# Scatter stage of a graph network: scan coefficients in PSUM, shared PSUM banks, counts ahead of the transposes

### What is the reference?

```python
gate = silu(edge_attr @ F1W + F1b) @ F2W + F2b
ei = emb[atom_z[src]]; ej = emb[atom_z[dst]]
gate = gate + (ei * (ej @ adapt)).sum(-1, keepdims=True)
mj = node_mult[dst]
msg = gate * h[dst] * (cw * mj)[:, None]
agg = segment_sum(msg, src, num_segments=N)
...
for i in range(4):
    score = (Q[src] * K[dst]).sum(-1) + 0.1 * (edge_attr * Q[src][:, :40]).sum(-1) + logm[dst]
    alpha = segment_softmax(score, src)
    aggi = segment_sum(alpha[:, None] * (h[dst] @ Wm[i]), src)
    ...
```

### What was edited?

The destination scan's coefficients `cfd`, two SBUF buffers, become one tile in PSUM (bank 6 on); ScalarE writes it once the scan of the tile before is done. To make room, the transposed edge attributes and the hidden layer share one bank, and the transposed one-hots share one with the gate product; the transposes now wait for `gate_used` of the tile before. The count matmuls come ahead of the transposes. The high one-hot gets one more column (NB is 49, NBE is 50), which the matmuls and the product leave out.

```diff
+                NBE = NB + 1
-                hi1 = [s_(f"hi1_{h}", [P, RT, NB], BF16) for h in range(2)]
+                hi1 = [s_(f"hi1_{h}", [P, RT, NBE], BF16) for h in range(2)]
-                cfd = [s_(f"cfd_{h}", [P, DW, RT + 1]) for h in range(2)]
...
-                turn_ps = bank_bf(bank[2])
-                match_ps = psum[:, 3 * 512:5 * 512]
-                eaT_b, hid_b, gate_b = bank[5], bank[6], bank[7]
+                match_ps = psum[:, 2 * 512:4 * 512]
+                eaT_b = hid_b = bank[4]
+                turn_ps, gate_b = bank_bf(bank[5]), bank[5]
+                cfd = psum[:, 6 * 512:6 * 512 + DW * (RT + 1)].rearrange("p (f t) -> p f t", f=DW)
...
                     nc.vector.tensor_tensor(
-                        hi1[h][:, :, :], iota_b[:, 0:NB].unsqueeze(1).broadcast_to([P, RT, NB]),
-                        hi_s[:, bass.ds(c0, RT)].unsqueeze(2).broadcast_to([P, RT, NB]), ALU.is_equal
+                        hi1[h][:, :, :], iota_b[:, 0:NBE].unsqueeze(1).broadcast_to([P, RT, NBE]),
+                        hi_s[:, bass.ds(c0, RT)].unsqueeze(2).broadcast_to([P, RT, NBE]), ALU.is_equal
                     ).then_inc(hot, 1)
...
                             for j in range(RT):
+                                ins = nc.tensor.matmul(counts_ps[:, :, j + 1], lo1[h][:, j, :], hi1[h][:, j, 0:NB],
+                                                       start=True, stop=True)
+                            ins.then_inc(counted, 1)
+                            pe.wait_ge(gate_used, n)
+                            hold()
+                            for j in range(RT):
                                 ins = nc.tensor.transpose(turn_ps[:, j * P:(j + 1) * P], lo1[h][:, j, :],
                                                           ident_b[:, :])
                             ins.then_inc(turned, 1)
-                            for j in range(RT):
-                                ins = nc.tensor.matmul(counts_ps[:, :, j + 1], lo1[h][:, j, :], hi1[h][:, j, :],
-                                                       start=True, stop=True)
-                            ins.then_inc(counted, 1)
...
                             act.wait_ge(hc_ok, n)
-                            nc.scalar.copy(cfd[h][:, :, 1:RT + 1],
+                            act.wait_ge(scanned, n)
+                            nc.scalar.copy(cfd[:, :, 1:RT + 1],
                                            same_d[:, bass.ds(c0, RT)].unsqueeze(1).broadcast_to([P, DW, RT]))
...
                             nc.vector.tensor_tensor_scan(
-                                flat(dsc[h][:, :, :]), flat(cfd[h][:, :, :]), flat(dsc[h][:, :, :]), 0.0,
+                                flat(dsc[h][:, :, :]), flat(cfd), flat(dsc[h][:, :, :]), 0.0,
                                 ALU.mult, ALU.add).then_inc(scanned, 1)
```

More of the change, by code:

```diff
@@ L961, in _ @@
                                 ins = nc.tensor.matmul(got_ps[:, j * NB:(j + 1) * NB], mates[:, j * P:(j + 1) * P],
-                                                       hi1[h][:, j, :], start=False, stop=True)
+                                                       hi1[h][:, j, 0:NB], start=False, stop=True)
                             ins.then_inc(got, 1)
@@ L974, in _ @@
                 def _(act):
-                    act.wait_ge(prep, 6)
+                    act.wait_ge(prep, 5)
                     with act.Fori(0, RLOOPS) as i:
@@ L1006, in _ @@
                             nc.scalar.copy(row[:, :, C_SRC + 1], src_i[:, bass.ds(c0, RT)])
-                            act.wait_ge(scanned, n)
+                            act.wait_ge(scanned, n + 1)
                             nc.scalar.copy(row[:, :, C_MULT:C_HC],
@@ L1019, in _ @@
                     p.link(nc.vector.memset(carry_on[:, :, 0], 0.0))
-                    for h in range(2):
-                        p.link(nc.vector.memset(cfd[h][:, :, 0], 0.0))
+                    p.link(nc.vector.memset(cfd[:, :, 0], 0.0))
                     p.link(nc.vector.tensor_copy(vcd[:, :], first_d[:, :]))
-                    for s in (hc_ok, hc_ok, got_used, gate_used):
+                    for s in (hc_ok, hc_ok, got_used, gate_used, scanned):
                         nc.vector.sem_inc(s, 1)
@@ L1042, in _ @@
                             nc.vector.tensor_tensor_scan(
-                                flat(dsc[h][:, :, :]), flat(cfd[h][:, :, :]), flat(dsc[h][:, :, :]), 0.0,
+                                flat(dsc[h][:, :, :]), flat(cfd), flat(dsc[h][:, :, :]), 0.0,
                                 ALU.mult, ALU.add).then_inc(scanned, 1)
-                            dve.wait_ge(scanned, n)
+                            dve.wait_ge(scanned, n + 1)
                             nc.vector.tensor_copy(vcd[:, :], dsc[h][:, :, RT]).then_inc(c.sem, 1)
@@ L1059, in _ @@
                                 prod[:, :, :], got_ps[:, 0:RT * NB].rearrange("p (j n) -> p j n", j=RT),
-                                hi1[h][:, :, :], ALU.mult).then_inc(got_used, 1)
+                                hi1[h][:, :, 0:NB], ALU.mult).then_inc(got_used, 1)
                             dve.wait_ge(got_used, n + 1)
```

### What does the profiler show before the change?

The page is one execution under the profiler, slowest core; times in us unless marked ns, Lnnn a source line. Parts: engine busy times, 40 slices in busy tenths (PEclk is TensorE's granted clock), DMA queues, the critical chain, the costliest instruction groups (busy, mean ns, idle before and its releaser), DMA issues. The chain is left out here.

```text
span 14712.4 us, 86651 instructions
## 1 busy us (share of the span) xinstructions
PE 2636.8 (18%) x17725; PEld 1928.0 (13%) x17725; DVE 7049.7 (48%) x10087; ACT 4615.9 (31%) x5307; POOL 9931.6 (68%) x10069
## 2 busy tenths in 40 slices
PE   7688888700000000100000100000100000000000
PEld 3366666600000000100000100000100000000000
DVE  8666666689544444444444444444444444211112
ACT  7655555544222222222222222222222222111111
POOL 2277777700477777677777677777677776677776
PEclk9966766655555555555555555555555555555555
DMA  8033333388333333233333233332233332111111
GB/s 315 20 105 104 105 104 105 102 298 309 122 94 95 92 95 92 71 93 96 93 94 93 69 95 93 96 94 90 72 95 93 96 93 85 36 42 40 40 42 37
DMA packets 687000, 1471.85 MB, mean 100 GB/s; under 512 B 312628, under 2 KB 397300, under 8 KB 672228
## 3 DMA queue, kind: packets, MB, share of 16 engines
q1 hardware_dynamic: 275206, 694.30, 14.1%
q0 software_dynamic: 347104, 503.20, 13.1%
q10 hardware_dynamic: 64638, 273.82, 4.6%
HBM read 925.19 MB, written 545.37 MB: 100 GB/s over the span
## 5 line engine op out<-in xcount | busy, mean ns | idle before, releaser
L1440 POOL DMA_INDIRECT arena<-node_rows,di x6272 | 6020.0, 960 | 2028.7 <-issue 2000.3
L1527 DVE SCALAR_TENSOR_TENSOR arena<-ea,arena 128x1120 f32<-128x1120 f32 x224 | 298.9, 1335 | 3965.4 <-DMA arena<-node_rows,di 3965.4
L901 POOL DMA_INDIRECT edge_rows_by_src<-rows_pl,pos_pl x1568 | 1771.0, 1129 | 512.2 <-issue 477.6
L1440 POOL DMA_INDIRECT arena<-source_rows,pair_i x1568 | 1483.2, 946 | 544.1 <-issue 499.4
L1578 DVE TENSOR_TENSOR_SCAN v<-banks,v 128x1421 f32<-128x1421 f32 (+1 forms) x280 | 869.7, 3106 | 1457.4 <-ACT v L1462 1449.7
L1674 PE MATMUL banks<-ident,vc 128*49 128x128 f32 x6 | 2.5, 420 | 8251.9 <-DVE diag L1690 8251.9
L1472 ACT ACTIVATE banks<-d 128x28 f32<-128x28 f32 x224 | 44.3, 198 | 4284.4 <-DVE d L1558 4284.4
L1674 PEld LDWEIGHTS banks<-ident,vc 128*49 128x49 f32 x6 | 0.9, 157 | 8253.5 <-issue 8253.5
L1484 ACT COPY so<-v 128x1372 f32<-128x1372 f32 (+1 forms) x280 | 759.9, 2714 | 181.4 <-DVE v L1578 181.4
L1533 DVE TENSOR_TENSOR_SCAN banks<-banks,qi 128x1392 f32<-128x1392 f32 x224 | 686.7, 3065 | 7.7
L1655 POOL DMA_INDIRECT fx<-state_rows,fix_i x6 | 5.7, 950 | 970.8 <-POOLq L1591 864.9
(11 more groups left out here) (354 smaller groups left out, 12307.4 us busy)
## 6 DMA issues: line engine op xcount, KB each, us to landing
state_rows<-so ACTq DMA_DIRECT2D x336, 700.0 KB, 3.3
arena<-fill_rows SPq DMA_DIRECT2D x280, 672.0 KB, 6.1
ea<-edge_attr_by_src SPq DMA_DIRECT2D x224, 560.0 KB
arena<-node_rows,di POOLq DMA_INDIRECT x6272
arena<-edge_rows_by_src SPq DMA_DIRECT2D x28, 2408.0 KB, 8.1
er<-edge_rows_by_src SPq DMA_DIRECT2D x28, 2408.0 KB, 8.1
dst_fill_rows<-zeros_cn SPq DMA_DIRECT2D x56, 1134.0 KB
new_d_pl<-dst_fill_rows SPq DMA_DIRECT2D x196, 324.0 KB, 3.2
```

The source lines that it names most:

```text
L901: nc.gpsimd.indirect_dma_start(out=wide, out_offset=bass.IndirectOffsetOnAxis(ap=pos[q][:, j:j + 1], axis=0), in_=rows[q][:, j, :], in_off ...
L1440: nc.gpsimd.indirect_dma_start(out=out, out_offset=None, in_=src, in_offset=bass.IndirectOffsetOnAxis(ap=idx, axis=0)).then_inc(m["g_lande ...
L1527: nc.vector.scalar_tensor_tensor(gh[:, :, 0:RBF], ea[h][:, :, 0:RBF], 0.1, gh[:, :, 0:RBF], ALU.mult, ALU.add).then_inc(m["rows_used"][h], 1)
```

### How fast was the old version?

| | |
|---|---|
| median of 3 runs | 14637.18 us (14614.86 to 14642.17) |
| profiled execution: time, span | 14714.18 us, 14712.4 us |
| GpSimd busy over the span | 9931.6 us (68%) |
| L901 scatter, GpSimd | 1568 of mean 1129 ns, in all 1771.0 us, idle before them 512.2 us |
| scatter stage, stretch 1000 to 1500 us: busy | PE 413.34, DVE 339.18, ACT 297.72, POOL 393.70 us |
| the same stretch: granted TensorE clock | 0.69 |
| L1042 destination scan, DVE (1000 to 2300 us) | 113 of mean 1679 ns, 128x729 f32 |
| L1036 scan of the counts, DVE | 113 of mean 1074 ns, 128x441 f32 |
| L848, L851 one-hots, DVE | mean 1214 and 557 ns |
| L1051 destination product, DVE | mean 841 ns |
| L984 copy of the coefficients, ACT | mean 731 ns |
| L920 and L924, PE | eight transposes, eight count matmuls per tile |

### What happened to the run time?

Change in run time: -0.86%.

| | before | after |
|---|---|---|
| time, median (4 runs each) | 14639.67 us (14614.86 to 14647.86) | 14513.37 us (14509.30 to 14518.73) |
| ratio to before | | 0.9914, 95% interval 0.9902 to 0.9927 |
| scatter stage, first to last transfer started | 698.1 to 2945.7 us | 697.9 to 2815.9 us |
| GpSimd time in the 1568 scatter transfers | 1771.0 us | 1641.5 us |
| granted TensorE clock, 1000 to 2300 us | 0.69 | 0.74 |

The kernel is 126 us faster. The stage begins at the same time in both traces and ends 129.8 us sooner (its length goes from 2247.6 to 2118.0 us). The 1568 transfers themselves take 129.5 us less, while the idle time before them is the same (512.2 and 512.5 us). So the gain lies inside the transfers.

The account below looks back on a forecast made before the run. GpSimd's indirect transfers were taken to bound the scatter stage: 8 x 1.275 + 0.28 = 10.5 us per tile, 10.55 with something for the one-hot, instead of 11.47, over 196 tiles saves 180 us, giving 14460 us, range 14410 to 14570.

Parts of the forecast that it names:

- 180 us saved: Scatter stage: a tile takes 10.5 us, or 10.55 with something kept for the one-hot, instead of 11.47, times 196 tiles.
- GpSimd's transfers set the end of the stage, one after the other: Scatter stage: 1568 indirect transfers, one per 1.434 us, are the whole stage; GpSimd waits for no other engine.
- a transfer that starts inside a VectorE instruction with two SBUF inputs is held until that instruction ends: Scatter stage: transfers started inside the destination scan took 1.89 us, undisturbed ones 0.97; coefficients in PSUM should remove this loss.
- The scan costs about 0.9 us per tile: Scatter stage: the 1.68 us destination scan on VectorE costs GpSimd's transfers about 0.9 us per tile.
- What is left over per tile: Scatter stage after the change: 0.28 us under the product; a tile takes 10.5 us, or 10.55 with something for the one-hot.
- the high one-hot's 0.3: Scatter stage: the high one-hot costs transfers about 0.3 us per tile; whether its even length removes this was left open.
- 0.84 squared over twice 1.28: Product on L1051, 0.84 us with two SBUF operands: catches transfers by chance, about 0.28 us per tile.
- The rest of the change does not lie on the path: Scatter stage: the moved scan input, saved buffer and counts order shorten nothing on the path; they matter only off it.
- TensorE's round grows by 0.5 us for the gate product and may fall to a lower clock: TensorE's scatter round: transposes wait about 0.5 us; round grows from 9.7 to about 10.1 us; clock may fall below 0.69.
- the 10.8 and 11.8 us per tile that were named for a slower clock: Scatter stage: below clock 0.69 TensorE paces near 10.8 us; at 0.5 the serialized round reaches 11.8, about 14700 us total.
- Eight times the 0.159 us: Scatter transfers: mean 0.16 us above the undisturbed 0.97, put at 1.29 us per tile of eight, about 250 us in all.
- 9.7 plus 0.5 us: TensorE's scatter round: about 9.7 us, put at about 10.1 with the later transposes, just under GpSimd's 10.5.

### Why was the prediction right, and where its size was off?

The prediction was 14460 us, in a range of 14410 to 14570, from 180 us saved; 126 us were saved.

The main cause of the measured gain: the destination scan, with its coefficients in SBUF, held 195 of GpSimd's transfers for 175.6 us in all, and with the coefficients in PSUM it holds none. Under the three other long VectorE instructions with two SBUF inputs, 46 us of this came back, so that 129.8 us were left of it in the stage.

- *GpSimd's transfers set the end of the stage, one after the other.* Right. After the change it waited for another engine once in the stretch looked at, and the 129.5 us that the transfers lost match the 129.8 us by which the stage ended sooner.
- *The main cause: a transfer that starts inside a VectorE instruction with two SBUF inputs is held until that instruction ends, and the destination scan holds none once its coefficients are in PSUM.* Right, and shown by an experiment: with the coefficients alone moved back to SBUF, in one buffer, the kernel took 14676.83 us, 163 us more than the 14513.37 of the changed one, with 195 transfers of up to 2.41 us under the scan. The Trainium skill, page "SBUF — State Buffer", section "Who interferes with whom", states that VectorE and GpSimd share one SBUF port pair as an exclusive lock, and that a VectorE instruction with two SBUF inputs contends with a GpSimd instruction that reads SBUF. The trace agrees where VectorE was running first: at most 0.98 us for a transfer under the scan from PSUM, up to 2.41 under the scan from SBUF.
- *The scan costs about 0.9 us per tile.* Right: 175.6 us over 195 tiles is 0.90.
- *What is left over per tile, 0.28 us under the product and at most 0.07 of the high one-hot's 0.3.* This is the term that was mis-sized: 0.35 us times 196 is 69 us, and 116.8 us were left. The product cost 22.2 us and not 55. Its formula, 0.84 squared over twice 1.28, counts every start in the product at the full time left of it; but a held transfer ends 0.8 us after the product and an undisturbed one takes 0.97, so the last 0.17 us cost nothing. With 0.67 in place of 0.84 the formula gives 34 us (an estimate), and the rest is where the starts happened to fall. The high one-hot kept 51.9 of its 68.3 us; the sum had taken most of it off with no row for that, and the even width did nothing (14505.56 us with the odd one). The low one-hot cost 42.1 us. It has two SBUF inputs and is the longer of the two, but the sum put it at nothing and gave no reason; no transfer had been lengthened under it before. Before, the scan released GpSimd at the same moment each time (the next transfer started 1.07 to 1.09 us after its end), and the low one-hot always came 0.04 to 0.15 us too late to catch it. Without the scan's hold the starts fall anywhere, and the low one-hot, 1.21 us long with two SBUF inputs, catches some. With its operand and the high one-hot's in PSUM, the kernel took 14404.89 us, 108 us less (some 6 of them the batch's), so the holds under these two are what the change left to gain. Two errors cancel here in part, by luck: the product was put 33 us too high and the two one-hots together 80 us too low.
- *The rest of the change does not lie on the path.* Right for the order of the counts (14498.97 us without it) and the width. But the rest is not free in every setting: with the coefficients in SBUF it cost about 43 us over the kernel before, 31 of them by longer holds under the scan. The prediction had no such term.
- *TensorE's round grows by 0.5 us for the gate product and may fall to a lower clock.* The 0.5 us are there (59.6 us in 120 tiles). The fall is not: in the stretch from 1000 to 2300 us the granted clock rose from 0.69 to 0.74, and to 0.78 where the stage was shortest, with the operand of the one-hots in PSUM too. These are means between the levels of 1.2 and 2.4 GHz. TensorE kept 1.0 us of wait for loads per tile. The one wait of GpSimd in that stretch was 0.3 us, for VectorE. No run brought TensorE to set the pace, so the 10.8 and 11.8 us per tile that were named for a slower clock stay untested.
- *Small slips in the sums.* Eight times the 0.159 us by which the mean stood above 0.97 is 1.27 us and not 1.29, and 9.7 plus 0.5 us is 10.2 and not 10.1. The forecast does not hang on either.

### What carries over to other kernels?

Where GpSimd issues indirect transfers back to back, compare the mean with the minimum of their durations, and look at which VectorE instructions the long ones start in. One operand moved to PSUM removed the hold here at no cost to VectorE. Then count every long VectorE instruction with two SBUF inputs, and not only those that catch transfers today: one hold fixes the moment of the next start, and with it gone the others catch what they missed.

### What did the runs show of the hardware?

Who is held depends on the order of start. The low one-hot, started 0.06 us after a transfer in the kernel that has the scan's coefficients back in SBUF, took 1.21 us, and the transfer 0.97: neither delayed the other. The same one-hot, started 0.28 us ahead of a transfer, stretched it to 1.77 us.

The scan from SBUF shows the boundary, in two places of that same kernel (start us, duration us):

```profile
1010.19 1.74 DVE L1045 TENSOR_TENSOR_SCAN dsc_pl<-cfd_pl,dsc_pl 128x729 f32<-128x729 f32 x1
1010.22 0.97 POOL L902 DMA_INDIRECT edge_rows_by_src<-rows_pl,pos_pl  x1 [0.30 <-issue]
...
1475.65 1.68 DVE L1045 TENSOR_TENSOR_SCAN dsc_pl<-cfd_pl,dsc_pl 128x729 f32<-128x729 f32 x1
1475.70 2.40 POOL L902 DMA_INDIRECT edge_rows_by_src<-rows_pl,pos_pl  x1 [0.31 <-issue]
```

In all, 20 transfers started 0.00 to 0.04 us after the scan did: they took 0.97 us, and the scan 1.71 to 1.75 us instead of its 1.68. Those that started 0.05 us after it took 2.40 or 2.41 us, and the scan 1.68. With the coefficients in PSUM, transfers that started so early left both as they were (0.97 and 1.68 us). So a transfer that starts in the scan's first 0.04 us is not held, and it delays VectorE by 0.07 us at most.

A held transfer ended 0.76 to 0.86 us after the VectorE instruction did, so if its own work stays 0.97 us, some 0.1 to 0.2 us of it is done before it is held (an estimate). That is also why an instruction with less than 0.17 us left to run lengthens nothing visibly. The f32 product and the bf16 comparisons hold transfers as the f32 scan does. A scan with one PSUM input lengthened none: of the 294 transfers that started in it after the change, none took more than 0.98 us.

The same page of the Trainium skill, section "SBUF: two separate sides", says that whichever of the two engines' instructions starts first gets the pair for the whole instruction and the other fully blocks. For VectorE first, the runs agree. A transfer that was first did not block VectorE for its whole 0.97 us: the one-hot 0.06 us behind it kept its 1.21 us, and the scan lost 0.07 us at most. On this the measurement decides.
